# A two-layer decoder kernel whose first layer becomes one block: recurrence and similarity of batch b+1 interleaved with the experts of batch b, state sums in four column groups

## What was changed

The three passes of layer one, for all four batches, become one block without barriers. Each engine's work is written as two streams of steps with planned times (the recurrence and similarity of batch b at 200 b, the experts of batch b at 200 (b + 1)), and `weave` puts them into one fixed order per engine. Rows and transposed rows are held twice, so that batch b+1 starts while batch b is in the experts. The four sums of a state are issued together after its four scans, to four column groups (h has 8 buffers in place of 4). The output bias of the recurrence is added by GpSimd to the doubled input rows, where a TensorE product put it into the accumulator before. The relu moves from VectorE to ScalarE, and the experts run one after the other.

Layer one writes its rows and transposed rows to memory (x3, x3T); layer two, a loop over two passes, loads them again. Layer one waits at its start for the weights of its first products alone; the weights of layer two are loaded after layer one, and its first block waits for all of them. The transposition after the polynomial attention is left out. In the last sublayer the gate and up weights of an expert come in one transfer, laid out by partition, and the down weights in one of that form.

The diff, cut to its core:

```diff
+def weave(*streams):
+    waiting = [[next(s), n, s] for n, s in enumerate(streams)]
+    while waiting:
+        first = min(waiting, key=lambda w: w[:2])
+        following = next(first[2], None)
+        if following is None:
+            waiting.remove(first)
+        else:
+            first[0] = following
+def joined(parts):
+    for part in parts:
+        for time in part:
+            yield time
...
+def norm_steps(nc, st, N, X, sem, dve, base, row, at):
+    def finish(j):
+        dve.wait_ge(sem["rstd_ready"], 2 * (base + j) + 2)
+        nc.vector.tensor_scalar(X[:, j, :], X[:, j, :], N.meanvar[:, j, 0:1], N.rstd[:, j:j + 1],
+                                ALU.subtract, ALU.mult).then_inc(sem["x_ready"], 1)
+    for j in range(NT):
+        yield at(j)
+        row(j)
+        dve.wait_ge(sem["row_ready"], base + j + 1)
+        nc.vector.bn_stats(N.stats[:, j, :], X[:, j, :]).then_inc(sem["stats_ready"], 1)
+        dve.wait_ge(sem["stats_ready"], base + j + 1)
+        nc.vector.bn_aggr(N.meanvar[:, j, :], N.stats[:, j, :]).then_inc(sem["var_ready"], 1)
+        if j:
+            finish(j - 1)
+    yield at(NT)
+    finish(NT - 1)
...
+def transpose_steps(nc, st, X, sem, pe, base, banks, at):
+    for j in range(NT):
+        yield at(j + 1) + 0.2
+        pe.wait_ge(sem["x_ready"], base + j + 1)
+        for k in range(KC):
+            last = nc.tensor.transpose(st.ps[:, banks[j], k * P:(k + 1) * P], X[:, j, k * P:(k + 1) * P], st.ident[:, :])
+        last.then_inc(sem["xt_psum"], 1)
...
+PERIOD = 200.0
+class MixPlan:
+    xp = staticmethod(lambda c: 4.7 * c)
+    z = 18.8
+    kv = 22.3
+    soft = 22.2
+    delta = 26.0
+    scan = staticmethod(lambda i: 30.5 + 1.53 * i)
+    spread = staticmethod(lambda s: 27.0 + s if s < 2 else MixPlan.scan(KC * (s - 1)) + 0.4)
+    total = staticmethod(lambda s: MixPlan.scan(KC * s + KC - 1) + 1.5)
+    sums = 129.0
+    y = staticmethod(lambda c: 129.5 + 1.2 * c)
+    out = staticmethod(lambda k, j: 134.0 + 4.0 * k + j)
+    row = staticmethod(lambda j: 150.0 + 1.5 * j)
+    mix = 159.0
+    similar = staticmethod(lambda j: 164.0 + j)
+    affine = staticmethod(lambda j: 172.0 + 2 * j)
+    final = staticmethod(lambda j: 184.0 + 2 * j)
...
+def mix_tensor(nc, st, sem, pe, b):
+    X, XT, base, nth = st.x[b % 2], st.xT[b % 2], PERIOD * b, mix_nth
+    A, M = st.mixing, MixPlan
+    for c in range(KC):
+        for k in range(KC):
+            yield base + M.xp(c) + 0.9 * k
+            if c == 0 and k == 0:
+                pe.wait_ge(sem["xT_loaded"], nth("xT_loaded", b, 16))
+                if b == 0:
+                    pe.wait_ge(st.loaded["first"], 16 * st.loads["first"])
+            if k == 0 and b:
...
+    def spread(s):
+        if s == 0:
+            pe.wait_ge(sem["delta_ready"], nth("delta_ready", b, 1))
+        if s == 1:
+            pe.wait_ge(sem["kvT_ready"], nth("kvT_ready", b, 1))
+        if s >= 2:
+            pe.wait_ge(sem["spread_copied"], nth("spread_copied", b, s - 1))
+            by_dve = (s - 1) * KC - shared_out((s - 1) * KC)
+            pe.wait_ge(sem["own_product"], nth("own_product", b, by_dve))
+        nc.tensor.matmul(st.ps[:, 1 + s % 2, :], st.ident[0:STATE, s:s + 1].to_broadcast([STATE, P]), A.delta[:, :],
+                         start=True, stop=True).then_inc(sem["spread_psum"], 1)
+    yield base + M.spread(0)
+    spread(0)
+    yield base + M.spread(1)
+    spread(1)
+    for s in range(STATE):
+        if s + 2 < STATE and s:
+            yield base + M.spread(s + 1)
+            spread(s + 1)
+        if s == STATE - 2:
+            yield base + M.spread(s + 1)
+            spread(s + 1)
+        yield base + M.total(s)
+        if s == 0:
+            pe.wait_ge(sem["kv_ready"], nth("kv_ready", b, 1))
+        pe.wait_ge(sem["scanned"], nth("scanned", b, KC * (s + 1)))
+        for c in range(KC):
+            last = nc.tensor.matmul(st.ps[c * 32:(c + 1) * 32, 3, :], st.ones_at[:, 32 - s:64 - s],
+                                    A.h[:, (s * KC + c) % HRING, :], start=(s == 0), stop=(s == STATE - 1),
+                                    tile_position=(0, c * 32))
+        last.then_inc(sem["summed"], 1)
...
+    for k in range(KC):
+        for j in range(NT):
+            yield base + M.out(k, j)
+            if b == 0 and k == j == 0:
+                pe.wait_ge(st.loaded["out"], 16 * st.loads["out"])
+            pe.wait_ge(sem["y_ready"], nth("y_ready", b, max(j, k) + 1))
+            last = nc.tensor.matmul(st.ps[:, Y_BANKS[j], :], A.h[:, k, j * P:(j + 1) * P], st.w_o[:, k, :],
+                                    start=(k == 0), stop=(k == KC - 1))
+            if k == KC - 1:
+                last.then_inc(sem["out_psum"], 1)
+    for time in transpose_steps(nc, st, X, sem, pe, 2 * NT * b, Y_BANKS, lambda j: base + M.row(j)):
+        yield time
+    yield base + M.mix
...
+def mix_gpsimd(nc, st, sem, pool, b):
+    X, base, nth = st.x[b % 2], PERIOD * b, mix_nth
+    A, M = st.mixing, MixPlan
+    for j in range(NT):
+        yield base + 16.0 + 1.5 * j
+        if b == 0 and j == 0:
+            pool.wait_ge(st.loaded["out"], 16 * st.loads["out"])
+        pool.wait_ge(sem["doubled"], nth("doubled", b, j + 1))
+        nc.gpsimd.tensor_tensor(X[:, j, :], X[:, j, :], st.bias_o[:, :], ALU.add).then_inc(sem["x_biased"], 1)
...
+    for i in range(STATE * KC):
+        s, c = i // KC, i % KC
+        yield base + M.scan(i)
+        if i + 1 < STATE * KC and by_vector(i + 1):
+            own_product(i + 1)
+        if by_vector(i):
+            dve.wait_ge(sem["own_product"], nth("own_product", b, i + 1 - shared_out(i + 1)))
+        else:
+            dve.wait_ge(sem["product"], nth("product", b, shared_out(i + 1)))
+        if s >= 2:
+            dve.wait_ge(sem["summed"], nth("summed", b, s - 1))
+        nc.vector.tensor_tensor_scan(
+            A.h[:, i % HRING, :], decay_ps[:, c, s:s + 1].to_broadcast([P, S]),
+            A.u[:, i % RING, :], 0.0, ALU.mult, ALU.add).then_inc(sem["scanned"], 1)
+    yield base + M.sums
...
+FFN_WORK = ((0.0, 0.0), (19.0, 4.0), (27.0, 8.0), (127.0, 74.0), (160.0, 87.0), (195.0, 112.0), (201.0, 118.0))
+def ffn_time(work):
+    for (t0, w0), (t1, w1) in zip(FFN_WORK, FFN_WORK[1:]):
+        if work <= w1:
+            return t0 + (work - w0) * (t1 - t0) / (w1 - w0)
+    return t1 + work - w1
+MM = 0.858
+FFN_ONE = (KC * NF + NF * NT) * MM
+ffn_up_at = lambda e, f, k: ffn_time(1.0 + FFN_ONE * e + MM * (KC * f + k))
+ffn_down_at = lambda e, j, f: ffn_time(1.0 + FFN_ONE * e + MM * (KC * NF + NF * j + f))
...
+    yield base + 0.1
+    pe.wait_ge(mixed["xt_ready"], mix_nth("xt_ready", b, 2 * NT))
+    if b == 0:
+        pe.wait_ge(st.loaded["ffn"], 16 * st.loads["ffn"])
+    else:
+        pe.wait_ge(sem["xt_ready"], nth("xt_ready", b - 1, NT))
+    for j in range(NT):
+        for k in range(KC):
+            last = nc.tensor.matmul(st.ps[:, 7, 2 * j:2 * j + 2], XT[:, k, j * P:(j + 1) * P],
+                                    st.w_g[:, k, :], start=(k == 0), stop=(k == KC - 1))
+    last.then_inc(sem["score_psum"], 1)
+    for e, (up, down) in enumerate(((st.w_1a, st.w_1b), (st.w_0a, st.w_0b))):
+        for f in range(NF):
+            m = NF * e + f
+            for k in range(KC):
+                yield base + ffn_up_at(e, f, k)
+                if m >= 2 and k == 0:
+                    pe.wait_ge(sem["h_ready"], nth("h_ready", b, m - 1))
+                last = nc.tensor.matmul(st.ps[:, 4 + f % 2, :], up[:, k, f * P:(f + 1) * P], XT[:, k, :],
+                                        start=(k == 0), stop=(k == KC - 1))
+            last.then_inc(sem["up_psum"], 1)
+        for j in range(NT):
+            m = NT * e + j
+            for f in range(NF):
+                yield base + ffn_down_at(e, j, f)
+                if m == 0 and f == 0:
+                    pe.wait_ge(sem["score_ready"], nth("score_ready", b, 1))
+                if m >= 2 and f == 0:
+                    used, nth_row = (sem["part_row"], m - 1) if m - 2 < NT else (sem["row_ready"], m - 1 - NT)
+                    per = "part_row" if m - 2 < NT else "row_ready"
+                    pe.wait_ge(used, nth(per, b, nth_row))
+                if j == 0:
+                    pe.wait_ge(sem["h_ready"], nth("h_ready", b, NF * e + f + 1))
+                last = nc.tensor.matmul(st.ps[:, 6 + j % 2, :], F.hT[:, f, j * P:(j + 1) * P], down[:, f, :],
+                                        start=(f == 0), stop=(f == NF - 1))
+            last.then_inc(sem["out_psum"], 1)
...
+def ffn_sync(nc, st, sem, sp, T, b):
+    base, nth = PERIOD * (b + 1), ffn_nth
+    yield base + 20.0
+    if b == 0:
+        sp.wait_ge(st.made["filled"], 1)
+    part = T["expert_rows"][b * (SLOTS // NB):(b + 1) * (SLOTS // NB), :].rearrange("(p q) (k d) -> p (q k) d", p=P, k=KC)
+    sp.dma_start(part, st.zeros[:, :].unsqueeze(1).to_broadcast([P, TILES // NB * KC, P])).then_inc(st.loaded["zeroed"], 16)
```

(158 more changed lines are left out.)

809 lines of the change are left out of this document (377 added, 432 removed).

## The program it belongs to

```python
def _L0_attn_ref(x, proj_in_w, proj_in_b, proj_out_w, proj_out_b, A, B_w, C_w, D_param):
    x_proj = x @ proj_in_w.T + proj_in_b
    delta = softplus(x_proj @ B_w.T)
    sigA = sigmoid(A)
    def step(h, inp):
        x_t, d_t = inp
        h = h * sigA + x_t[:, :, None] * d_t[:, None, :]
        y_t = h.sum(axis=1) @ C_w.T + D_param * x_t      # sum over the 512 channels
        return (h, y_t)
    y = scan(step) over the 512 rows
    return y @ proj_out_w.T + proj_out_b + x
def _L0_xattn_ref(p, k_v, W_k, b_k, ln_gamma, ln_beta):
    kv = k_v @ W_k.T + b_k
    out = einsum('bij,bjd->bid', p, kv)
    sim = einsum('bid,bjd->bij', out, kv) * scale
    sim = normalised(sim) * ln_gamma + ln_beta
    return softmax(sim, axis=-1)
def _L0_ffn_ref(x, Wg, W0a, b0a, W0b, b0b, W1a, b1a, W1b, b1b):
    top_expert = argmax(softmax(x @ Wg.T), axis=-1)
    out0 = gelu(x @ W0a.T + b0a) @ W0b.T + b0b
    out1 = relu(x @ W1a.T + b1a) @ W1b.T + b1b
    return where(top_expert == 0, out0, out1)
x = _layernorm(x + _L0_attn_ref(x, ...))
x = _layernorm(x + _L0_xattn_ref(x, ctx_512, ...))
x = _layernorm(x + _L0_ffn_ref(x, ...))
x = _layernorm(x + _L1_attn_ref(x, ...))     # causal polynomial attention
x = _layernorm(x + _L1_xattn_ref(x, ctx_512, ctx_512, ...))  # causal softmax attention
x = _layernorm(x + _L1_ffn_ref(x, ...))      # 32 experts, 4 for each row
```

## The kernel as it stood

| what | value |
|---|---|
| median of three runs | 3225.49 us |
| profiled execution | 3228.23 us, span 3226.7 us |
| TensorE busy | 2833.9 us, 88% of the span |
| VectorE busy | 1366.5 us, 42% |
| ScalarE busy | 738.0 us, 23% |
| GpSimd busy | 737.7 us, 23% |
| TensorE idle ahead of transposes, for normalised rows (VectorE, L57) | 91.8 us |
| TensorE idle ahead of expert products, for weights (DMA, L1640) | 16.5 us |

### Its profile

One profiled execution on the slowest core, in us unless ns is written; L12 is line 12 of the kernel. 1 busy time (PEld: TensorE's weight loads), 2 busy tenths in 40 slices (PEclk: granted clock), 3 DMA queues, 4 the chain that ended last, 5 costly groups with the idle time before them and its releaser, 6 DMA issues. The chain is left out here.

```text
span 3226.7 us, 32677 instructions
## 1 busy us (share of the span) xinstructions
PE 2833.9 (88%) x10001; PEld 1271.9 (39%) x10002; DVE 1366.5 (42%) x2154; ACT 738.0 (23%) x1526; POOL 737.7 (23%) x789
## 2 busy tenths in 40 slices
PE   3979898797989779798978979897799989999987
PEld 1144334314443431344343234434344445555543
DVE  1931366394136529413563841455331022222227
ACT  1120235212022531202253120235310011111122
POOL 1710211071021108102110801211006012222236
PEclk9879997887999788799988879998899999999998
DMA  9000000400000040000003000000234046656536
GB/s 322 1 26 0 0 1 1 125 1 26 0 1 1 1 125 0 27 0 0 1 1 110 15 27 0 1 1 1 97 133 190 0 129 200 190 185 192 163 113 196
DMA packets 150780, 209.92 MB, mean 65 GB/s; under 512 B 11328, under 2 KB 97344, under 8 KB 150656
## 3 DMA queue, kind: packets, MB, share of 16 engines
q1 hardware_dynamic: 125056, 124.40, 12.1%
q0 software_dynamic: 25600, 83.91, 7.7%
HBM read 202.90 MB, written 79.69 MB: 88 GB/s over the span
## 5 line engine op out<-in xcount | busy, mean ns | idle before, releaser
L267 POOL TENSOR_TENSOR u<-xpT,dbc 128x512 f32<-128x512 f32 x224 | 276.4, 1264 | 529.3 <-ACT dbc L252 514.6
L298 DVE TENSOR_TENSOR_SCAN h<-ps,u 128x512 f32<-128x512 f32 x256 | 291.7, 1201 | 29.8 <-POOL u L267 18.3
L1640 PE MATMUL ps_expert<-w_gu,rowsT 128*128 x768 | 272.5, 499 | 16.5 <-DMA w_dn<-in_w_down 16.4
L210 PE MATMUL ps<-h,ones_at 128*32 128x512 f32 x512 | 225.3, 733 | 9.4 <-DVE h L298 3.4
L568 PE MATMUL ps<-w_qkv,x_rowsT 128*128 128x512 f32 x384 | 180.6, 628 | 5.8 <-PEq L1184 5.8
L1660 PE MATMUL ps_expert<-w_dn,hT_exp 96*128 x384 | 181.2, 593 | 0.6 <-DVE hT_exp L1699 0.6
L1640 PEld LDWEIGHTS ps_expert<-w_gu,rowsT 128*128 128x128 f32 x768 | 141.1, 194 | 99.7 <-issue 24.8
L754 DVE TENSOR_TENSOR sq<-sq 128x1024 f32<-128x1024 f32 (+3 forms) x128 | 105.6, 835 | 135.9 <-POOL sq L701 135.9
L1004 DVE TENSOR_REDUCE nmx<-ps 128x2 f32<-128x256 f32 (+3 forms) x128 | 105.5, 824 | 102.7 <-PE ps L839 101.5
L934 ACT ACTIVATE pr<-ps,nmx 128x128 f32<-128x128 f32 (+3 forms) x256 | 120.7, 522 | 119.3 <-DVE nmx L1004 119.3
L692 POOL TENSOR_TENSOR sq<-sq,r_rows 128x1024 f32<-128x1024 f32 x16 | 37.5, 2346 | 478.7 <-DVE r_rows L719 478.7
(11 more groups left out here) (256 smaller groups left out, 4537.7 us busy)
## 6 DMA issues: line engine op xcount, KB each, us to landing
w_gu<-in_w_gate SPq DMA_DIRECT2D x96, 384.0 KB
w_gu<-in_w_up SPq DMA_DIRECT2D x96, 384.0 KB
w_dn<-in_w_down SPq DMA_DIRECT2D x96, 384.0 KB
expert_rows<-zeros SPq DMA_DIRECT2D x4, 6144.0 KB, 25.7
rows<-expert_rows POOLq DMA_DIRECT2D x96, 256.0 KB, 3.1
expert_out<-y_exp POOLq DMA_DIRECT2D x96, 256.0 KB, 2.4
x_inT<-in_xT SPq DMA_DIRECT2D x5, 1024.0 KB, 6.5
x_rows<-in_x SPq DMA_DIRECT2D x4, 1024.0 KB, 6.5
```

The source lines that it names most:

```text
L210: nc.tensor.matmul(st.ps[c * 32:(c + 1) * 32, 4, :], st.ones_at[:, 32 - s:64 - s], h[:, i % RING, :], start=(s == 0), stop=(s == STATE - 1 ...
L267: nc.gpsimd.tensor_tensor(u[:, i % RING, :], xpT[:, c, :], dbc[:, s % 2, :], ALU.mult).then_inc(sem["product"], 1)
L298: nc.vector.tensor_tensor_scan(h[:, i % RING, :], decay_ps[:, c, s:s + 1].to_broadcast([P, S]), u[:, i % RING, :], 0.0, ALU.mult, ALU.add) ...
L1640: last = nc.tensor.matmul(ps[:, 2 + p, 0:2 * INNER], rowsT[:, p, k, :], w_gu[:, bass.ds(at, 1), k, :].rearrange("p a n -> p (a n)"), start ...
```

## Forecast, written ahead of the run

TensorE's summed work was taken to bound the woven stages. Layer one with loading was to fall from 1215 to 950 us, 265 less; with 12 from layer two and 13 from weight transfers, 290 less: 2935 us, range 2870 to 3010.

## On the chip

Faster: a run takes 7.0% less time than it did.

The changed kernel takes 3000.34 us (median of four runs, 2995.13 to 3001.65), against 3225.69 us before: a ratio of 0.9297, 95% interval 0.9281 to 0.9313, so 225 us less. In the runs further down each ratio is to the kernel before as it ran beside them (medians 3229.59 and 3227.86 us), leaving out one slow execution of 3518.75 us, of the kernel with its streams in turn. The profiled execution took 2995.13 us, its span is 2993.6 us (3226.7 before).

A forecast was written before the change was run, and what follows sets the result against it.

The forecast's parts named there:

- The main cause: Layer one: recurrence and similarity woven with another batch's experts, TensorE's summed work setting three periods of 210 us.
- the 64 sums of a batch: Recurrence in layer one: the sums, issued in four column groups, take 15 us in place of 56.4 us.
- The reading that TensorE was nearly the only limit of the recurrence: Recurrence before the change: TensorE busy for 122.4 of 130.2 us, so taken as nearly the only limit.
- The step on the woven period: Layer one's woven periods: about 205 us of TensorE work, with stalls of a fixed order 210 us each.
- The step on the first batch: Start of layer one: the first batch's recurrence and similarity, running alone, take 163 us.
- The step on layer two: Layer two: the transposes left out and fewer waits give 12 us.
- The small terms: First weights land after 10 us; layer two's weight loading costs about 25; larger expert weight transfers save 13 of 16.5.
- The way to a slower time: Woven periods: engines wait on the other stream, sums do not overlap, period 310 us, some 3250 us; slower 0.04.

## Afterwards

### Why the prediction came close, and which of its steps failed

**The main cause was named rightly, and it carries nearly all of the gain.** The prediction said that similarity and recurrence of one batch would run beside the experts of another, that TensorE's work would then set the period, and that the kernel would take 2935 us (2870 to 3010). It takes 3000.3 us: 225 us less than before, where 290 were forecast. With the same kernel's two streams laid one behind the other it took 3234.7 us, 1.0013 (1.0000 to 1.0026) of the kernel before: the missing barriers, the cheap sums, the early start and the merged transfers gain nothing on balance without the weaving. The time of one batch through layer one shows how the parts work together (TensorE's work is its busy time; us):

| kernel | TensorE's work | its idle time | one batch |
|---|---|---|---|
| before, in three passes | 263.2 | 28.9 | 292.1 |
| changed, streams in turn | 241.8 | 55.3 | 297.1 |
| changed, woven, sums one by one | 264.7 | 9.7 | 274.4 |
| changed, woven, four sums together | 210.8 | 9.8 | 220.6 |

Weaving takes the idle time away, the cheap sums take work away, and without the weaving the work that they save comes back as waiting.

**The sums issued together, in four column groups, are what makes a woven period short.** The prediction put the 64 sums of a batch at 15 us in place of 56.4; they took 17.1 us (51.2 us in three periods, 1.07 us for each four). With the sums issued one by one between expert products the kernel took 3145.9 us, each woven period 50 to 57 us more, and all of that was TensorE's busy time. So the gain is not the sum of two parts: the change without cheap sums gave 84 us, the change without weaving nothing, both together 225. On the page "TensorEngine Tiling (Array Packing)" of the Trainium skill, section Key Properties, tiles are said to operate independently. The trace agrees, with eight instructions in 1.00 us.

**The reading that TensorE was nearly the only limit of the recurrence was wrong.** The prediction took it from a busy time of 122.4 of 130.2 us. But the sums went at the pace of the scans: from the first scan to the last VectorE was busy for 77.6 of 81.8 us, as TensorE was for 79.6, and in a batch's first layer the weight loads of the sums waited 42.4 us for scans. Runs of the changed kernel's first batch, whose recurrence has no experts beside it, bear this out: with the dear sums, one by one, its scans took 76.5 us from first to last at a granted clock of 0.96, and with the cheap ones, TensorE kept busy by useless products, 77.9 us at 0.91. For the same reason the sums one by one were no measure of four instructions in one column group, as the prediction took them: they too went to the four groups in turn, each behind the wait on its own scan. The period came near all the same, as it was added up from TensorE's work and the 15 us rested on products in two groups at once.

**The step on the woven period was too short by 10.6 us.** It said 205 us of TensorE work and 210 us in all; measured were 210.8 us of work and 9.8 us of idle time, 220.6 us (means of three). Of the work the sums are 2.1 us more than forecast. Another part is the price of changing shape, which the sum left out: expert products of one shape follow one another in 0.86 us, but one that stands behind a sum or a spread row takes 1.05 us. One such product for each of 16 states makes some 3 us (an estimate from these two figures). The same section of that page of the Trainium skill says that changing the tiling mode drains the engine. The 0.1 to 0.2 us for each change would fit that, but no run shows that a drain is what costs them. The idle time is mostly for normalised rows ahead of transposes (26.0 us of 29 in the three periods). How near that second limit lies was shown by leaving out half of the experts' second products: TensorE had 19 to 27 us less work a period, the period fell by 10 to 18 us, and the rest came back as waiting, mostly for those rows. That run was expected at 2885 to 2915 us, and took 2929.6.

**The step on the first batch failed: it had no term for a lower clock.** The first batch's recurrence and similarity, alone, were put at 163 us, 4 less than the two passes had taken before (167.3); they took 174.9. TensorE waited for the scans ahead of every four sums (16 waits, 30.4 us), and the granted clock there was 0.51 (0.79 before), the lower of its two levels, 1.2 GHz. Sum and spread row lie on the loop of the scans and took 1.9 and 2.1 us in place of 1.1 each in a woven period; the scans took 86.2 us from first to last, 81.6 before. Two useless products for each state, which fill TensorE's waits there, brought the clock to 0.91, the scans to 77.9 us, the first batch to 162.5 us and the kernel to 2985.3 us. With the sums one by one, which keep TensorE busier there, the clock was 0.96 and that batch took 162.0 us. So part of what weaving gives is the clock: some 37 us of the 234 between the streams in turn and the woven ones, by an estimate (12.4 us for each of the three batches that the weaving covers).

**The step on layer two failed for the same reason.** The prediction booked 12 us for the transposes left out after the polynomial attention and for fewer waits; layer two took 1109 us, where it had taken 1108. In the first batch the polynomial pass did get 1.8 us shorter, but the softmax pass behind it grew from 124.7 to 129.4 us, with a granted clock of 0.50 in the first 20 us of its scores (0.70 before), after TensorE had stood idle for 12.4 us (9.2 before). With the 16 transposes put back, for nothing, that clock was 0.69, the pass took 125.0 us and layer two 1095.3 us, 13.6 less; the kernel took 0.9252 of the time before, where the changed one has 0.9297. The Trainium skill, "TensorE: Matmul & The Clock Gate", section What's actually happening, has it that "the default state is throttled, and activity releases the throttle". These two pairs of runs agree: with products put back the granted clock rose from 0.51 to 0.91 and from 0.50 to 0.69.

**The small terms came near.** The first product started at 10.1 us in place of 46.8, and 28.0 us were paid back where layer two's weights load with TensorE idle (10 and 25 predicted). The last sublayer got 17.4 us shorter (13 predicted). Put into the kernel before alone, the merged transfers took it to 3212.2 us, 0.9958 (0.9944 to 0.9972), with the wait of the expert products for weights down from 16.5 to 7.0 us.

**The way to a slower time** that the prediction named, a period of 310 us in which the streams wait for each other, did not come about: over the three periods TensorE was idle 29 us of 662. (Its price does not add up: three periods 100 us longer give 3235 us from the prediction's own 2935, not 3250.) What remains open is how the 9.8 us of idle time and the changes of shape share in what an order with fewer changes could give; no such order was run. Nor was a kernel with the four sums issued together in one column group, which would part what the groups give from what issuing them together gives.

### What to carry to other kernels

Before stages of several batches are woven, add up each engine's work in all of them: the sum on the busiest engine is the estimate of the new period (here 210.8 us of 220.6), and work saved on that engine counted here only once the weaving was there. Where work is taken off TensorE in a stage that does not bind on it, look at the granted clock of that stage and of the next one in the trace after: here two such savings cost 12 and 14 us, and a few useless products gave them back. Do not take a high busy share for the limit: before the change TensorE was busy for 122 of 130 us in the recurrence, at the pace of VectorE's scans. And count instructions of another shape between dense products at more than their own time, here by 0.1 to 0.2 us each.

### What the runs showed of the hardware that was not expected

- Putting work back made the kernel faster twice: 32 products in the first batch's scans (3000.3 to 2985.3 us), 16 transposes for each batch ahead of the softmax pass (layer two 1108.9 to 1095.3 us). The granted clock in the stretch concerned went from 0.51 to 0.91 and from 0.50 to 0.69.
- Products of 128x128 by 512 in float32 take 0.86 us from start to start in a row of their own, 1.05 us behind a product into 32 columns, which itself takes 0.98 us alone between them and 1.00 us with three others in the other column groups.
